# Head norms of the second token group moved ahead of the chunk loop, softmax product behind the gated tile, first LayerNorm on ScalarE

**Trace summary.** One profiled execution on the slowest core, in us unless ns is written; L12 is line 12 of the kernel. 1 busy time (PEld: TensorE's weight loads), 2 busy tenths in 40 slices (PEclk: granted clock), 3 DMA queues, 4 the chain that ended last, 5 costly groups with the idle time before them and its releaser, 6 DMA issues.

```text
span 580.6 us, 10102 instructions
## 1 busy us (share of the span) xinstructions
PE 541.6 (93%) x3648; PEld 446.2 (77%) x3648; DVE 384.7 (66%) x751; ACT 223.8 (39%) x398; POOL 315.5 (54%) x246
## 2 busy tenths in 40 slices
PE   7867997998997999999999999999999999999996
PEld 6866875876785877878887887878887788888885
DVE  6897677899778777789547568489356644342334
ACT  3583344464443433534423333533423233322231
POOL 3077013579766654558554454549445466566652
PEclk9988998999999999999999999999999999999999
DMA  8379627577775879998656657798656759879871
GB/s 297 121 239 330 231 46 215 156 231 259 243 244 192 275 245 241 244 258 246 216 151 214 184 166 243 210 251 252 189 181 204 216 186 298 259 241 299 258 220 36
DMA packets 84385, 127.56 MB, mean 220 GB/s; under 512 B 7504, under 2 KB 42480, under 8 KB 84336
## 3 DMA queue, kind: packets, MB, share of 16 engines
q1 hardware_dynamic: 81744, 123.77, 69.4%
q10 hardware_dynamic: 2592, 3.15, 1.6%
HBM read 103.56 MB, written 23.33 MB: 219 GB/s over the span
## 4 chain that ended last, share of the span: by engine, by line
PE 70%; DVE 23%; issue 4%; ACT 2%; DMA 1%; DVEq 0%
PE FF L1181 19%; PE FF L1183 18%; PE FF L1182 18%; DVE prob L911 2%; PE AT L1344 2%; PE AT L1326 2%; PE AT L1237 2%; DVE hid L1025 2%; DVE prob L888 2%; PE AT L1301 1%; PE AT L1181 1%; DVE nw L733 1%; PE AT L1183 1%; DVE st L744 1%; PE AT L1182 1%
## 5 line engine op out<-in xcount | busy, mean ns | idle before, releaser
L411 POOL TENSOR_TENSOR h_lo<-hid,h_hi 128x512 fp32r<-128x512 f32 x95 | 123.5, 1300 | 136.3 <-ACT h_hi L610 136.1
L407 POOL TENSOR_TENSOR hid<-t_gate,hid 128x512 f32<-128x512 f32 x95 | 125.2, 1318 | 90.9 <-DVE hid L1025 90.9
L1181 PE MATMUL FF<-x_hi,up_w 128*128 128x512 f32 x384 | 155.3, 404 | 13.1 <-DVE t_gate L1009 8.8
L1009 DVE SCALAR_TENSOR_TENSOR t_gate<-t_gate,FF 128x512 f32<-128x512 f32 x96 | 65.6, 684 | 135.5 <-ACT t_gate L598 135.4
L1183 PE MATMUL FF<-x_hi,up_w 128*128 128x512 f32 x384 | 150.3, 391 | 0.0
L1182 PE MATMUL FF<-x_lo,up_w 128*128 128x512 f32 x384 | 150.2, 391 | 0.0
L598 ACT ACTIVATE t_gate<-FF 128x512 f32<-128x512 f32 x96 | 57.4, 598 | 227.2 <-PE FF L1183 227.1
L1181 PEld LDWEIGHTS FF<-x_hi,up_w 128*128 128x128 f32 x384 | 72.4, 189 | 34.0 <-issue 10.8
L1183 PEld LDWEIGHTS FF<-x_hi,up_w 128*128 128x128 f32 x384 | 72.3, 188 | 15.6
L1182 PEld LDWEIGHTS FF<-x_lo,up_w 128*128 128x128 f32 x384 | 72.5, 189 | 13.1
L1181 PE MATMUL FF<-h_hi,dn_w 128*128 128x512 f32 x192 | 76.8, 400 | 0.3 <-DVE h_lo L1166 0.3
(11 more groups left out here) (182 smaller groups left out, 737.7 us busy)
## 6 DMA issues: line engine op xcount, KB each, us to landing
up_w<-w_dram SPq DMA_DIRECT2D x79, 512.0 KB, 4.8
dn_w<-w_dram SPq DMA_DIRECT2D x79, 256.0 KB, 4.7
cb<-c_dram SPq DMA_DIRECT2D x63, 192.0 KB, 4.0
w_dram<-up_w SPq DMA_DIRECT2D x17, 512.0 KB, 3.9
wr<-w_ffn SPq DMA_DIRECT2D x21, 384.0 KB, 5.0
cb<-c_dram SPq DMA_DIRECT2D x62, 128.0 KB
w_dram<-ws SPq DMA_DIRECT2D x7, 768.0 KB, 8.3
w_dram<-dn_w SPq DMA_DIRECT2D x17, 256.0 KB, 4.0
```

The costliest lines, as they stand in the source:

```text
L407: G.tensor_tensor(hid[i % 2][:], t_gate[i % 2][:], hid[i % 2][:], ALU.mult).then_inc(sem["h"], 1)
L411: G.tensor_tensor(h_lo[i % 3][:], hid[i % 2][:], h_hi[i % 3][:].bitcast(F32), ALU.subtract)\
L1009: V.scalar_tensor_tensor(t_gate[i % 2][:], t_gate[i % 2][:], 1.0, G_BANK, ALU.add, ALU.mult)\
L1181: T.matmul(dst, left[0], right[0], start=first, stop=False)
```

**Starting point.**

| what | value |
|---|---|
| median of three runs | 582.68 us (581.5 to 582.68) |
| the profiled execution's own time | 582.58 us |
| its span | 580.6 us |
| TensorE (PE) busy | 541.6 us, 93% |
| VectorE (DVE) busy | 384.7 us, 66% |
| GpSimd (POOL) busy | 315.5 us, 54% |
| ScalarE (ACT) busy | 223.8 us, 39% |
| chain that ended last | PE 70%, DVE 23%, issue 4%, ACT 2%, DMA 1% |

**Task.**

```python
q = _ln((_layernorm(x) @ Wq + bq).reshape(b, s1, H, HD), qn_w, qn_b)
k, k_dca = _ln(y_main @ Wk + bk, ...), _ln(y_dca @ Wk_dca + b, ...)   # head by head
x = x + (_attn(q, k, v) + _attn(q, k_dca, v_dca)) @ Wo + bo
h = _layernorm(x)
probs = softmax(h @ gate_weight.T); topv, topi = top_k(probs, 8)
topv = topv / topv.sum(); active = (topv * alpha >= TAU) | fallback
routing_weights = topv * active / (topv * active).sum()
for each expert e:
    g, u = split(h @ w_gu[e].T)
    acc += (silu(g) * u) @ w_d[e].T * combine[:, e]
out = x + acc
```

**Patch.** Group 1's key and query projections, squares, variances, head norms and key transposes leave the first chunks of the loop: the projections stand between group 0's output projection and second norm, the norms beside the router. For this, group 1's turned x gets a buffer of its own (`second_hi`, `second_lo`), and group 0's second norm and logits use banks of FF. In the first table the slots below 9 are dropped and those from 48 on come one later. LN1's application for the later groups goes from VectorE (slots 35, 36) to ScalarE (45, 48), and the softmax product of slot 33 to slot 34, behind `gated`. Two weight splits of GpSimd stand behind the second softmax product and group 1's context.

```diff
+def first_slots(steps):
+    return {k + (k >= 48): v for k, v in steps.items() if k >= 9}
...
+    second_hi = at(early_x, "second_hi", [P, 2, KC, HALF], F32R)
+    second_lo = at(early_x, "second_lo", [P, 2, KC, HALF], F32R)
...
# GpSimd
-            for c in range(5, EARLY):
-                split_low(c)
             pool.wait_ge(sem["prob"], 2)
-            pool.wait_ge(sem["split_lo"], EARLY)
+            pool.wait_ge(sem["prob_b"], 2)
             low_bias("wq", B_Q, (32,))
             low_bias("wk", B_K, (32, 96))
             context_low(1)
+            for c in range(5, EARLY):
+                split_low(c)
...
# ScalarE
-            norm_next()
...
+            norm_next(1, 0)
+            norm_next(1, 1)
             exps(0, 0)
...
             x_high(1, 0)
+            x_high(1, 1)
+            split_high(6)
             rsqrt(5, 0, 2, rl[:, 1, 0:2])
-            x_high(1, 1)
+            key_squares(1, 0)
+            key_squares(1, 1)
             rsqrt(6, 2, 4, rl[:, 1, 2:4])
-            A.preload_act_table_set("exp_and_others")
+            query_squares(1, 0)
+            query_squares(1, 1)
             x2_high(0, 0)
             x2_high(0, 1)
             copy_logits(0)
             logit_exp(0)
+            rsqrt(7, 0, 128, rs[:].rearrange("p i n -> p (i n)"))
+            A.preload_act_table_set("exp_and_others")
...
-            ahead = {57: [(x_high, 0)], 58: [(x_high, 1)], 62: [(query_squares, 0)], 64: [(query_squares, 1)]}
+            ahead = {45: [(norm_next, 0)], 48: [(norm_next, 1)], 57: [(x_high, 0)], 58: [(x_high, 1)], 62: [(query_squares, 0)], 64: [(query_squares, 1)]}
...
# VectorE
+            x_low(1, 0)
+            x_low(1, 1)
             for h in range(2):
                 residual(0, h)
...
             x2_low(0, 0)
             x2_low(0, 1)
-            x_low(1, 0)
-            x_low(1, 1)
+            key_sums(1, 0)
+            key_sums(1, 1)
+            query_sums(1, 0)
             router_max(0)
+            query_sums(1, 1)
+            dve.wait_ge(sem["qss"], 4)
+            variance(7, heads_var, 1.0 / HD, HEAD_EPS, 0, 128)
             router_top(0)
...
             router_weights(0)
-            query_sums(1, 0)
-            query_sums(1, 1)
...
+            early_stored()
+            gated(0)
+            polish(7, heads_rs, 0, 128)
+            key_norm(1, 0)
+            key_norm(1, 1)
+            shared_up(0)
+            query_norm(1, 0)
+            query_norm(1, 1)
...
-                30: [(sums, 1, 0), (reciprocals, 1)], 31: [(normalise, 1, 0)], 33: [(normalise, 1, 1)],
+                30: [(sums, 1, 0), (reciprocals, 1)], 31: [(normalise, 1, 0)], 34: [(normalise, 1, 1)],
...
-            ahead = {11: [(moments1, 0)], 12: [(moments1, 1)], 13: [(scale1,)], 35: [(norm1, 0)], 36: [(norm1, 1)],
+            ahead = {11: [(moments1, 0)], 12: [(moments1, 1)], 13: [(scale1,), (shift_next,)],
...
# TensorE
             scores(0, 0)
+            busy(12)
             scores(0, 1)
...
             project_o(0, 0)
             project_o(0, 1)
-            busy(4)
-            busy(9, "res", 2)
+            project_k(1, 0)
+            project_k(1, 1)
+            project_q(1, 0)
+            project_q(1, 1)
+            busy(6, bank=FF[:, 1, :])
             x2_transposes(0, 0)
...
             up(0, 0, 0)
             up(0, 0, 1)
-            project_q(1, 0)
-            project_q(1, 1)
-            project_k(1, 0)
+            busy(20, bank=FF[:, 3, :])
             combined_transposes(0)
-            project_k(1, 1)
             for c in range(SPREAD):
                 spread(c)
-
-            keys_first = {0: [(project_k, 0)], 1: [(project_k, 1)]}
+            k_transposes(1)
+
+            keys_first = {0: [(project_k, 0)], 1: [(project_k, 1)], 8: [(k_transposes,)]}
             steps = {
-                8: [(k_transposes,)],
```

More of the change, by code:

```diff
@@ L177, in build, with query_sq, x_parts, x2_turned @@
     s_ws = [nc.alloc_semaphore(f"s_ws{i}") for i in range(EARLY_RING)]
+    def query_sq(g, h):
+        return xn[:, 2 * h:2 * h + 2, :].rearrange("p a d -> p (a d)") if g == 1 else sq[h][:]
+    def x_parts(g, h):
+        return (second_hi[:, h], second_lo[:, h]) if g == 1 else (f_hi[:, h], f_lo[:, h])
+    def x2_turned(g, h):
+        return AT[:, (X0, Y0)[h], :] if g else FF[:, 2 + h, :]
+    def logit_bank(g):
+        return AT[:, Y1, :] if g else FF[:, 2, :]
     def raw_of(c):
@@ L431, in _ @@
             context_low(1)
+            for c in range(5, EARLY):
+                split_low(c)
             steps = {28: [(normalise, 0, 0)], 31: [(normalise, 0, 1)]}
+            tables = (first_slots(steps), steps, steps)
             for u in range(GROUPS):
@@ L442, in _ @@
                             hidden_low(i - 1)
-                        for step, *arg in steps.get(k, ()) if u < LAST else ():
+                        for step, *arg in tables[u].get(k, ()) if u < LAST else ():
                             step(u + 1, *arg)
@@ L463, in rsqrt, with norm_next @@
                 A.activation(dst, nw[:, 1, a:b], ACT.Exp, scale=-0.5).then_inc(sem["seed"], 1)
[L465 to L469, removed]
+            def norm_next(g, h):
+                act.wait_ge(sem["shift"], g)
+                act.wait_ge(sem["qT"], 2 * g)
+                for t in (2 * h, 2 * h + 1):
+                    ins = A.activation(xn[:, t, :], x1[:, TILES * g + t, :], ACT.Identity, scale=rl[:, 0, t:t + 1],
                                        bias=nw[:, 0, 72 + t:73 + t])
-                    if t % 2:
-                        ins.then_inc(sem["xn"], 1)
+                ins.then_inc(sem["xn"], 1)
             def first_pT(p):
@@ L507, in x_high @@
                 act.wait_ge(sem["xT"], 2 * g + h + 1)
-                wait("o", 2 * g + h - 1)
-                A.activation(f_hi[:, h].rearrange("p c t -> p (c t)"), FF[:, h, :] if g == 1 else AT[:, X0 + h, :], ACT.Copy)\
-                    .then_inc(sem["x_hi"], 1)
+                if g > 1:
+                    act.wait_ge(sem["o"], 2 * g + h - 1)
+                A.activation(x_parts(g, h)[0].rearrange("p c t -> p (c t)"), FF[:, h, :] if g == 1 else AT[:, X0 + h, :],
+                             ACT.Copy).then_inc(sem["x_hi"], 1)
             def key_squares(g, b):
@@ L519, in query_squares @@
                 act.wait_ge(sem["q"], 2 * g + h + 1)
-                act.wait_ge(sem["kss"], 2 * g if g else h + 1)
-                A.activation(sq[h][:], AT[:, X0 + h, :], ACT.Square).then_inc(sem["qsq"], 1)
+                if g == 1:
+                    act.wait_ge(sem["xT"], 4)
+                else:
+                    act.wait_ge(sem["kss"], 2 * g if g else h + 1)
+                A.activation(query_sq(g, h), AT[:, X0 + h, :], ACT.Square).then_inc(sem["qsq"], 1)
             def queries(g, h):
@@ L638, in _ @@
             high_weights("wv", "wr_in", 16, W_VM, W_O)
+            rsqrt(3, 0, 64, rs[:, 0, :])
             keys(0, 0)
-            rsqrt(3, 0, 64, rs[:, 0, :])
+            keys(0, 1)
             rsqrt(4, 68, 72, rl[:, 0, :])
-            keys(0, 1)
             values_store(0)
@@ L645, in _ @@
             high_weights("wo", "wr_in", 16, W_O, W_END)
-            for c in range(5):
+            for c in range(3):
                 split_high(c)
+            norm_next(1, 0)
+            norm_next(1, 1)
             exps(0, 0)
@@ L652, in _ @@
                              ACT.Copy).then_inc(sem["gate_w"], 1)
-            norm_next()
+            split_high(3)
+            split_high(4)
             exps(0, 1)
             act.wait_ge(sem["par_in"], 16)
+            copy_pT(0, 0)
             split_high(5)
-            split_high(6)
-            context_high(1)
-            copy_pT(0, 0)
             copy_pT(0, 1)
             first_pT(2)
+            context_high(1)
             first_pT(3)
@@ L673, in _ @@
             logit_exp(0)
+            rsqrt(7, 0, 128, rs[:].rearrange("p i n -> p (i n)"))
+            A.preload_act_table_set("exp_and_others")
             early_stored()
             gate_tanh(0)
-            query_squares(1, 0)
-            query_squares(1, 1)
             copy_combined(0)
[L679 to L682, removed]
+            for c in range(SPREAD):
+                spread_copy(c)
             keys_first = {1: [(key_squares, 0)], 2: [(key_squares, 1)]}
@@ L749, in moments, with second_stats, second_moments @@
                 lk(ins)
+            def second_stats(p):
+                return V.bn_stats(st[:, 0, p, :], x1[:, 6 + p, :])
+            def second_moments():
+                hold()
+                for p in range(2):
+                    ins = V.bn_aggr(mv[:, 0, 2 + p, :], st[:, 0, p, :])
+                lk(ins)
             def norm_scale(i):
@@ L767, in polish, with shift_next @@
                 newton_round(y, nw[:, 0, a:b], nw[:, 1, a:b])
-            def shift_next():
+            def shift_next(g):
```

(86 more changed lines are left out.)

23 lines of the change are left out of this document (10 added, 13 removed).

**Effect.** New time over old: 0.992, so faster.

The changed kernel took 577.5 us (median of 7 runs, 574.22 to 579.39) beside 582.43 us for the kernel before (7 runs, 580.06 to 582.68): a ratio of 0.992, interval 0.9892 to 0.9949. The profiled execution took 578.2 us, its span 576.3 us. TensorE (PE) was busy for 547.9 us, 95%, with 50 instructions more; VectorE (DVE) for 367.7 us, 64%.

The account below looks back on a forecast made before the run. TensorE waits for VectorE at the start and itself bounds the kernel from about 100 us; 582.7 - 3.5 (moved norms, 7 - 3.5) - 2.5 (steady part) - 0.5 (prologue) = 576.2 us, between 571.5 and 581.5 us.

Parts of the forecast that it names:

- the steady part: Loop from 60 to 200 us: softmax product behind the gated tile and LN1 off VectorE return about 2.5 us over three groups.
- The shorter prologue may give 0.5 us: Work ahead of the chunk loop: its becoming shorter was claimed to give perhaps 0.5 us.
- The cost of the moved head norms: Router stretch: later second norm transposes about 1.5 us, variance and square sums about 0.5 us, key transposes some 1.5 us; 3.5 us.
- The filler behind them: Ahead of the second norm's transposes: makes their delay about 1.5 us, from 1.1 us by the projections.
- The key transposes: Beside the router: they wait for norms that VectorE reaches behind the router, and still cost some 1.5 us.
- The gain of the moved head norms: First to fourth chunk: key norm, shared product and gated tile waits, key transposes and slow matmuls, some 7 us at stake.
- the slow steps of TensorE behind these waits: First chunks: five matmuls step by 0.43 us instead of 0.23 us, about 1 us lost.
- The slower outcome: ScalarE's added work delays second norm and router by 4 us, loop gains stay hidden: about 585 us; slower 0.09.

**Why the prediction was right, and where its steps were off.**

The forecast was 576.2 us between 571.5 and 581.5 us, and the kernel took 577.5 us. The direction and the range held: a gain of 4.9 us where 6.5 us were forecast. Of the parts the prologue gave far more and the steady part far less than forecast, and that these errors nearly cancelled is luck.

- **The main cause** is the order of work ahead of the loop. GpSimd's last two weight splits no longer run beside the second softmax product on VectorE; the four instructions of the two softmax products took 3.40 instead of 6.63 us. This alone, on the kernel before, gave 1.6 us by the ratio and 2.05 us at the first 26 chunks (0.75 us at the end of that profile, after a later collision of the two engines), and putting it back into the changed kernel cost 2.5 us by the medians. The prologue's new order of queries, transposes and filler gave another 1.3 us at chunk 0. The head norms moved ahead of the loop are the next part: with them left in the loop the kernel took 578.91 us, and at a like clock 2.3 to 2.6 us more than with them moved. But 1.5 us of that are a collision of the last weight split with the second norm, which ScalarE's new order avoids. The shift of the first table by one slot took 0.9 to 1.5 us away.
- **"The shorter prologue may give 0.5 us"** was mis-sized most. The second norm started 4.4 us earlier. I had the split in view as a move, not as something that slowed the products beside it, though GpSimd's 2.00 and 2.52 us subtractions stood beside VectorE's 4.52 us for two products in the trace of before.
- **The cost of the moved head norms, forecast at 3.5 us**, was about right in sum. The projections ended at about 62.3 us, while the second norm could have been transposed from about 61.2 us on: 1.1 us, as forecast. The filler behind them took 1.3 us more, where 0.4 us was forecast. The key transposes, forecast at 1.5 us, took 1.97 us at a low clock, and 1.09 us where the clock stayed full. In the execution whose clock stayed full (the changed kernel with LN1 and one softmax product put back), a lead of 4.55 us at the second norm was 1.4 us at the second chunk, 3.15 us less. In the changed kernel's own profile the clock was low from 80.0 to 86.8 us, and the lead was gone at the second chunk.
- **The gain of the moved head norms, forecast at 7 us**, had the right waits and too much beside them. The wait of 2.2 us for the key norm and of 1.5 us for the shared product went away, and between the second and the fourth chunk the kernel gained 6.5 us on the one before (from 1.27 us late to 5.22 us early). But the 7 us also counted the slow steps of TensorE behind these waits. They were the clock: 0.59 and 0.56 from 94 to 96 and from 96 to 98 us, by an estimate from these shares some 1.7 us lost. The changed kernel's profile also had a low clock, of 6.8 us and earlier. Net, at a clock of 0.999 the runs leave 2.3 to 2.6 us for this part, and by estimate 0.8 to 1.1 us without the avoided collision, against the forecast 3.5 us.
- **The steady part at 2.5 us over three groups** failed. The 4.9 us of waits for the gated tile between 60 and 200 us all lay in the first group's loop. In the kernel before such waits came to 0.7 us from 215 to 345 us and 1.8 us from 345 to 470 us, and the changed kernel shows the same 0.7 and 1.8 us. From chunk 24 to 95 the distance between the two changed by 0.16 us. The softmax product behind the gated tile and LN1 on ScalarE gave 0.9 us once, at chunk 12 of the first group. There VectorE also subtracts the weight parts, and with LN1 left on it its four instructions took 4.29 us beside GpSimd. The shift from slot 48 on took away a wait of 2.40 us ahead of chunk 17 and brought one of 1.08 us ahead of chunk 18 and one of 3.02 us ahead of chunk 23; without it the kernel took 575.63 us. I did not price the shift at all.
- **The slower outcome**, ScalarE delaying the second norm by 4 us, did not come. But a moved split can meet the norm: with the splits alone a VectorE instruction of 0.17 us took 1.68 us beside one.

The Trainium skill, "SBUF — State Buffer", section "SBUF: two separate sides", states that VectorE and GpSimd hold a shared pair of ports in turn, for a whole instruction, when VectorE has two SBUF inputs (and GpSimd reads SBUF) or runs in a two-port mode. The traces agree: in the changed kernel a 0.29 us router instruction took 1.36 us and ended 0.16 us after GpSimd's product beside it, and with only the splits moved the two-element one of 0.17 us took 1.68 us and ended 0.03 us after the split.

**What to carry to other kernels.**

Where VectorE sets the path, look first at what GpSimd runs beside it: moving two GpSimd subtractions off the softmax products gave about 2 us, and no work was removed. Look as well at where they land: behind a square root on ScalarE, one of them cost 1.5 us again beside an instruction of 0.17 us. Before adding up gains of several moved parts, mark the starts of the same instruction of every chunk in both kernels; here it showed that three quarters of the run gave nothing and that one slot's shift exchanged a wait of 2.40 us for waits of 1.08 and 3.02 us. Work moved into a wait is free only up to the other engine's lead there: the projections, and the filler left behind them, kept the second norm waiting 2.4 us although TensorE had idled at that place before. A stretch of low clock behind a wait should not be counted in what removing the wait returns: the changed kernel's profile had one of 6.8 us, earlier, where the kernel before had one of 3.4 us behind its waits.

**What the runs showed of the hardware.**

- TensorE's granted clock fell to half (1.2 of 2.4 GHz) for stretches of 3.4 or 6.8 us, in places that differed between executions. In the changed kernel's profile it was low from 80.0 us to 86.8 us, where TensorE had been busy for 17.09 of 18 us between 60 and 78 us and for 1.34 of 2 us between 78 and 80 us. In one that did the same work there (16.95 of 18 and 1.49 of 2 us) it was not, and the second chunk came 2.5 us earlier. Runs of one kernel follow the mean clock: the changed kernel took 574.22 us at 0.999, 577.5 us at 0.994 and 579.39 us at 0.988.
- GpSimd can turn a VectorE instruction on two elements a partition from 0.17 us into 1.68 us, so the length of VectorE's small instructions beside it says little of their work.
